# Four cross-attention layers on eight cores: a new order of all engines, later small loads, and the wide projection in four parts

**Profile.** One profiled execution on the slowest core, in us unless ns is written; L12 is line 12 of the kernel. 1 busy time (PEld: TensorE's weight loads), 2 busy tenths in 40 slices (PEclk: granted clock), 3 DMA queues, 4 the chain that ended last, 5 costly groups with the idle time before them and its releaser, 6 DMA issues.

```text
span 148.4 us, 4192 instructions; the slowest of 8 cores (144.7 to 148.4 us)
## 1 busy us (share of the span) xinstructions
PE 126.3 (85%) x1701; PEld 95.7 (64%) x1710; DVE 105.5 (71%) x206; ACT 84.9 (57%) x161; POOL 62.2 (42%) x65
## 2 busy tenths in 40 slices
...
GB/s 92 182 268 332 333 280 284 322 341 335 353 265 223 320 184 0 4 0 0 121 24 7 0 0 4 0 4 0 2 4 7 0 4 0 4 0 4 2 38 35
DMA packets 5223, 16.27 MB, mean 110 GB/s; under 512 B 722, under 2 KB 980, under 8 KB 5204
## 3 DMA queue, kind: packets, MB, share of 16 engines
...
HBM read 15.73 MB, written 0.26 MB: 108 GB/s over the span
## 4 chain that ended last, share of the span: by engine, by line
PE 69%; DMA 13%; DVE 10%; issue 4%; ACT 2%; SPq 1%; POOL 0%; DVEq 0%; POOLq 0%
PE ring L484 28%; DMA staging<-weights 13%; PE ring L737 8%; PE expo_bank L679 7%; PE mix_bank L718 7%; PE ring L490 7%; PE ring L727 3%; DVE shift_in_False L984 2%; PE max_banks L659 2%; PE expo_bank L688 2%; PE max_banks L643 1%; DVE o_rows L1024 1%; DVE w_o_lo L881 1%; PE max_banks L646 1%; PE max_banks L652 1%
## 5 line engine op out<-in xcount | busy, mean ns | idle before, releaser
L1110 POOL TENSOR_TENSOR expo_lo<-expo,expo_hi 128x512 f16<-128x512 f32 x23 | 28.6, 1256 | 33.5 <-ACT expo_hi L842 19.1
L834 ACT ACTIVATE expo<-expo_bank 128x512 f32<-128x512 f32 x32 | 18.4, 598 | 11.5 <-PE expo_bank L688 11.4
L484 PE MATMUL ring<-ctx_t_hi,w_k_hi 128*128 128x256 f16 x64 | 17.5, 273 | 0.8 <-DVE w_k_lo L881 0.8
L1073 POOL TENSOR_TENSOR w_v_lo<-staging,w_v_hi 128x1024 bf16<-128x1024 f32 x4 | 9.9, 2470 | 18.9 <-ACT w_v_hi L749 18.9
L484 PE MATMUL ring<-ctx_t_hi,w_k_lo 128*128 128x256 f16 x64 | 17.4, 273 | 0.0
L484 PE MATMUL ring<-ctx_t_lo,w_k_hi 128*128 128x256 f16 x64 | 17.4, 272 | 0.0
L484 PE MATMUL ring<-w_v_hi,ctx_t_hi 128*128 128x512 f16 x32 | 12.9, 403 | 3.8 <-DVE keys_lo L861 3.6
L842 ACT ACTIVATE expo_hi<-expo_bank 128x512 f16<-128x512 f32 x26 | 15.6, 605 | 0.0
L484 PE MATMUL ring<-w_v_hi,ctx_t_lo 128*128 128x512 f16 x32 | 12.9, 403 | 0.5
L490 PE MATMUL ring<-staging 128*128 128x256 f32 x32 | 9.8, 475 | 3.7 <-DMA staging<-weights 3.7
L984 DVE TENSOR_REDUCE shift_in_True<-max_banks 128x8 f32<-128x1024 f32 x8 | 9.7, 1219 | 2.8 <-PE max_banks L646 2.8
...
## 6 DMA issues: line engine op xcount, KB each, us to landing
...
tokens<-token_ids ACTq DMA_DIRECT2D x2, 0.1 KB
```

What stands on the lines that cost most here:

```text
L484: mm = nc.tensor.matmul(dst, lhs(a, c), rhs(b, c), start=c == 0 and a + b == 0, stop=c == chunks - 1 and a == 1)
L834: nc.scalar.activation(expo[:, n % P_LANES, :], expo_bank[n % 2][:, :], ACT.Exp).then_inc(exped, 1)
L1073: op = nc.gpsimd.tensor_tensor(lo, src, hi, ALU.subtract)
L1110: nc.gpsimd.tensor_tensor(lo, expo[:, n % P_LANES, :], hi, ALU.subtract).then_inc(split_pool, 1)
```

**Starting point.**

| | before |
|---|---|
| time, median (range) | 150.48 us (150.17 to 151.05) |
| time of the profiled execution | 150.16 us |
| its span, slowest core (core 0) | 148.4 us |
| spans of cores 0 to 7 | 148.4, 147.6, 144.7, 147.5, 146.9, 146.0, 145.4, 145.0 us |
| mean granted TensorE clock, cores 0 to 7 | 0.977, 0.977, 1.000, 0.988, 0.977, 0.987, 1.000, 0.987 |
| PE busy, core 0 | 126.3 us (85%) |
| DVE, ACT, POOL busy, core 0 | 105.5, 84.9, 62.2 us |
| chain that ended last, by engine | PE 69%, DMA 13%, DVE 10%, issue 4%, ACT 2% |
| low half of one exponent tile on POOL (128x512) | x23, 1256 ns each |
| loads issued: x_rows, norm weights, biases | 256 KB, 2 KB, 256 KB |
| DMA busy share and rate, 20 to 30 us, core 0 | 0.91, 293 GB/s |

**Computes.**

```python
def _L0_xattn_ref(hidden_states, encoder_hidden_states, mask_A, mask_B, Wq, Wk, Wv, Wo, bo, ...):   # L3 is the same
    q = hidden_states @ Wq                   # 256 x 1024
    k = encoder_hidden_states @ Wk           # 512 x 1024
    v = encoder_hidden_states @ Wv
    ...
    logits = jnp.einsum('bhqd,bhkd->bhqk', q, k) * scale
    ...                                      # col_bias: -20 (1 - mask) in the columns of four tokens
    probs = jax.nn.softmax(logits + col_bias[None, None, :, :], axis=-1)
    out = jnp.einsum('bhqk,bhkd->bhqd', probs, v)
    ...
    return out @ Wo + bo + residual

def _L1_xattn_ref(x, cond, wq, wk, wv, wo, norm_w):                                               # L2 is the same
    xn = rmsnorm(x, norm_w)
    ...                                      # grouped attention: wq 256 x 256, wk and wv 512 x 64
    return residual + out @ wo

x = _L0_xattn_ref(x, ctx_2048, ...)
x = _L1_xattn_ref(x, ctx_2048, ...)
x = _L2_xattn_ref(x, ctx_2048, ...)
x = _L3_xattn_ref(x, ctx_2048, ...)
```

**Change tried.** All four lists of `ORDER` are replaced; the diff below shows the parts of them that matter most. `X_ROWS_AFTER` goes from piece 11 (last piece of Wv of layer 0) to piece 15 (last piece of Wo of layer 0), so `x_rows`, `norm_weights` and `out_bias` are issued four pieces later. The first part of the wide output projection, which took tiles 0 to 3, becomes two parts of two tiles each (`proj0`, `proj1`). POOL makes 25 low halves of exponent tiles instead of 23 (in layer 3 all eight instead of six) and five more low halves of weight or context pieces, the context's (`prep.3`) among them; DVE makes so many fewer, and three more high halves of pieces. `PIECES` is only wrapped otherwise. In a list, `round.12` to `round.15` are kg and vg (the grouped key and value weights) and the two pieces of Wo of layer 0; `keys.0.2` empties the bank of keys of layer 0, unit 2.

```diff
 ORDER = {
     "pe": """
...
-        keys.0.0 keys1.0.2 keys2.0.2 keys3.0.2 keys1.0.3 keys2.0.3 keys3.0.3 keys.0.2 score.0.0.0 keys.0.3 vals1.0.0.0 vals2.0.0.0
-        vals1.0.1.0 vals2.0.1.0 shift.0.0.0 vals3.0.1.0 score.0.0.1 expo.0.0.0 vals.0.1.0 vals1.0.0.1 vals3.0.0.0 shift.0.0.1
...
-        expo.3.1.1 mix.3.1.0.1 proj2.3.0 proj.3.0 mix.3.1.1.0 turno.3.1.0 mix.3.1.1.1 turno.3.1.2 turno.3.1.3 proj1.3.1 proj2.3.1
-        proj.3.1
+        keys.0.0 keys1.0.3 keys2.0.3 keys1.0.2 keys3.0.3 keys2.0.2 score.0.0.0 vals1.0.0.0 keys3.0.2 keys.0.3 shift.0.0.0 keys.0.2
+        expo.0.0.0 vals2.0.0.0 vals1.0.1.0 vals2.0.1.0 score.0.0.1 vals3.0.1.0 vals.0.1.0 vals1.0.1.1 shift.0.0.1 vals3.0.0.0
...
+        turno.3.0.3 proj0.3.0 mix.3.1.0.1 turno.3.0.2 proj1.3.0 turno.3.1.0 mix.3.1.1.0 proj2.3.0 proj.3.0 mix.3.1.1.1 proj0.3.1
+        turno.3.1.2 turno.3.1.3 proj1.3.1 proj2.3.1 proj.3.1
     """,
     "act": """
...
-        round.11 keys.0.0 round.12 round.13 round.14 keys.0.2 round.15 keys.0.3 round.16 shift.0.0.0 round.17 expo.0.0.0.0
...
+        query.0.0 query.0.3 round.4 round.6 query.0.2 round.7 query.0.1 round.8 keys.0.1 keys.0.0 round.10 round.9 bias.0 round.11
+        round.12 round.13 keys.0.3 keys.0.2 round.14 expo.0.0.0.0 expo.0.0.0.1 exphi.0.0.0.1 exphi.0.0.0.0 vals.0.1.0 round.17
...
     "dve": """
-        extras.c extras.0 extras.3 prep.3 extras.q query.0.1 query.0.2 prep.5 prep.4 prep.6 query.0.0 query.0.3 keys.0.1 prep.9
-        prep.7 keys.0.0 prep.11 prep.14 keys.0.2 score.0.0.0 keys.0.3 prep.15 prep.16 score.0.0.1 vals.0.1.0 shift.0.0.1 expo.0.0.0.1
...
+        extras.c extras.0 extras.q extras.3 round.3 query.0.0 query.0.3 round.5 prep.5 prep.4 query.0.2 query.0.1 prep.7 prep.8
+        keys.0.1 keys.0.0 prep.10 prep.9 score.0.0.0 shift.0.0.0 keys.0.3 keys.0.2 prep.14 score.0.0.1 round.15 prep.15 vals.0.1.0
...
     "pool": """
-        ones.0 ones.1 ones.3 prep.8 prep.10 prep.12 front.0.0 prep.17 front.0.1 prep.13 prep.21 expo.0.0.1.0 expo.0.0.1.1 prep.23
-        expo.0.1.0.1 expo.0.1.0.0 prep.28 expo.0.1.1.0 expo.0.1.1.1 rms.1.0 prep.26 prep.18 rms.1.1 expo.1.0.0.0 expo.1.0.0.1 prep.30
...
+        prep.3 ones.0 ones.1 ones.3 prep.6 prep.11 prep.12 prep.13 expo.0.0.0.1 prep.17 expo.0.0.0.0 expo.0.1.0.0 prep.23 prep.21
+        front.0.0 prep.20 expo.0.1.0.1 front.0.1 expo.0.1.1.0 rms.1.0 prep.28 prep.19 prep.22 rms.1.1 expo.1.0.0.1 prep.24
...
-PARTS = {"keys": ("keys1", "keys2", "keys3", "keys"), "vals": ("vals1", "vals2", "vals3", "vals"), "proj": ("proj1", "proj2", "proj")}
-PROJ_TILES = {"proj1": (0, 4), "proj2": (4, 6), "proj": (6, 8)}
+PARTS = {"keys": ("keys1", "keys2", "keys3", "keys"), "vals": ("vals1", "vals2", "vals3", "vals"), "proj": ("proj0", "proj1", "proj2", "proj")}
+PROJ_TILES = {"proj0": (0, 2), "proj1": (2, 4), "proj2": (4, 6), "proj": (6, 8)}
...
-X_ROWS_AFTER = max(j for j, p in enumerate(PIECES) if p == ("v", 0))
+X_ROWS_AFTER = 15
```

More of the change, by code:

```diff
@@ L68 @@
     "pe": """
-        masks.0 query.0.1 query.0.2 query.0.0 bias.0 query.0.3 keys1.0.1 keys2.0.1 keys3.0.1 keys.0.1 keys1.0.0 keys2.0.0 keys3.0.0
-        keys.0.0 keys1.0.2 keys2.0.2 keys3.0.2 keys1.0.3 keys2.0.3 keys3.0.3 keys.0.2 score.0.0.0 keys.0.3 vals1.0.0.0 vals2.0.0.0
-        vals1.0.1.0 vals2.0.1.0 shift.0.0.0 vals3.0.1.0 score.0.0.1 expo.0.0.0 vals.0.1.0 vals1.0.0.1 vals3.0.0.0 shift.0.0.1
-        vals.0.0.0 vals2.0.0.1 expo.0.0.1 score.0.1.0 vals3.0.0.1 vals.0.0.1 mix.0.0.0.0 vals1.0.1.1 shift.0.1.0 mix.0.0.0.1
@@ L73 @@
[L73 to L84, removed]
@@ L85 @@
-        expo.3.1.1 mix.3.1.0.1 proj2.3.0 proj.3.0 mix.3.1.1.0 turno.3.1.0 mix.3.1.1.1 turno.3.1.2 turno.3.1.3 proj1.3.1 proj2.3.1
-        proj.3.1
+        masks.0 query.0.0 bias.0 query.0.3 query.0.2 query.0.1 keys1.0.1 keys2.0.1 keys3.0.1 keys.0.1 keys1.0.0 keys2.0.0 keys3.0.0
+        keys.0.0 keys1.0.3 keys2.0.3 keys1.0.2 keys3.0.3 keys2.0.2 score.0.0.0 vals1.0.0.0 keys3.0.2 keys.0.3 shift.0.0.0 keys.0.2
+        expo.0.0.0 vals2.0.0.0 vals1.0.1.0 vals2.0.1.0 score.0.0.1 vals3.0.1.0 vals.0.1.0 vals1.0.1.1 shift.0.0.1 vals3.0.0.0
@@ new lines @@
+        expo.0.0.1 vals2.0.1.1 score.0.1.0 vals.0.0.0 vals3.0.1.1 vals.0.1.1 shift.0.1.0 expo.0.1.0 mix.0.0.0.0 vals1.0.0.1
+        vals2.0.0.1 vals3.0.0.1 score.0.1.1 mix.0.0.0.1 vals.0.0.1 small.1 mix.0.0.1.0 turno.0.0.0 small.2 mix.0.0.1.1 shift.0.1.1
+        expo.0.1.1 turno.0.0.1 mix.0.1.0.0 proj0.0.0 proj1.0.0 mix.0.1.0.1 proj2.0.0 proj.0.0 mix.0.1.1.0 turno.0.1.0 mix.0.1.1.1
+        turnx.1.0 turno.0.1.1 proj0.0.1 query.1.0 proj1.0.1 proj2.0.1 score.1.0.0 proj.0.1 keys1.3.0 shift.1.0.0 expo.1.0.0
@@ new lines @@
+        score.1.0.1 keys2.3.0 keys3.3.0 keys.3.0 turnx.1.1 shift.1.0.1 expo.1.0.1 mix.1.0.0 query.1.1 keys1.3.2 keys2.3.2 score.1.1.0
+        vals1.3.1.0 keys3.3.2 vals2.3.1.0 shift.1.1.0 keys.3.2 score.1.1.1 expo.1.1.0 mix.1.0.1 vals3.3.1.0 vals.3.1.0 turno.1.0.0
+        shift.1.1.1 expo.1.1.1 proj.1.0 mix.1.1.0 keys1.3.3 keys2.3.3 keys3.3.3 mix.1.1.1 keys.3.3 turno.1.1.0 vals1.3.0.1
+        vals2.3.0.1 turnx.2.0 vals3.3.0.1 vals.3.0.1 proj.1.1 query.2.0 vals1.3.0.0 vals2.3.0.0 score.2.0.1 turnx.2.1 vals3.3.0.0
@@ new lines @@
+        vals.3.0.0 shift.2.0.1 expo.2.0.1 score.2.0.0 query.2.1 vals1.3.1.1 shift.2.0.0 expo.2.0.0 score.2.1.0 vals2.3.1.1 mix.2.0.1
+        shift.2.1.0 expo.2.1.0 score.2.1.1 vals3.3.1.1 mix.2.0.0 vals.3.1.1 turno.2.0.0 shift.2.1.1 expo.2.1.1 proj.2.0 mix.2.1.0
+        turnx.3.0 keys1.3.1 keys2.3.1 keys3.3.1 keys.3.1 mix.2.1.1 query.3.0.0 turno.2.1.0 query.3.0.1 score.3.0.0 proj.2.1
+        shift.3.0.0 turnx.3.1 expo.3.0.0 score.3.0.1 query.3.1.0 shift.3.0.1 expo.3.0.1 mix.3.0.0.0 score.3.1.0 query.3.1.1
@@ L87 @@
+        mix.3.0.0.1 shift.3.1.0 expo.3.1.0 mix.3.0.1.0 score.3.1.1 turno.3.0.0 mix.3.0.1.1 shift.3.1.1 expo.3.1.1 mix.3.1.0.0
+        turno.3.0.3 proj0.3.0 mix.3.1.0.1 turno.3.0.2 proj1.3.0 turno.3.1.0 mix.3.1.1.0 proj2.3.0 proj.3.0 mix.3.1.1.1 proj0.3.1
+        turno.3.1.2 turno.3.1.3 proj1.3.1 proj2.3.1 proj.3.1
     """,
     "act": """
-        round.3 query.0.1 round.4 round.5 query.0.2 round.6 bias.0 query.0.0 round.7 round.8 query.0.3 round.9 keys.0.1 round.10
-        round.11 keys.0.0 round.12 round.13 round.14 keys.0.2 round.15 keys.0.3 round.16 shift.0.0.0 round.17 expo.0.0.0.0
@@ L91 @@
[L91 to L102, removed]
@@ L103 @@
-        turno.3.1.2 turno.3.1.3
+        query.0.0 query.0.3 round.4 round.6 query.0.2 round.7 query.0.1 round.8 keys.0.1 keys.0.0 round.10 round.9 bias.0 round.11
+        round.12 round.13 keys.0.3 keys.0.2 round.14 expo.0.0.0.0 expo.0.0.0.1 exphi.0.0.0.1 exphi.0.0.0.0 vals.0.1.0 round.17
+        shift.0.0.1 expo.0.0.1.0 expo.0.0.1.1 exphi.0.0.1.0 vals.0.0.0 exphi.0.0.1.1 shift.0.1.0 vals.0.1.1 expo.0.1.0.0
+        exphi.0.1.0.0 expo.0.1.0.1 round.21 round.23 vals.0.0.1 exphi.0.1.0.1 small.1 turno.0.0.0 shift.0.1.1 small.2 expo.0.1.1.0
@@ new lines @@
+        turno.0.0.1 expo.0.1.1.1 exphi.0.1.1.0 exphi.0.1.1.1 round.24 front.1.0 round.28 turno.0.1.0 turnx.1.0 turno.0.1.1 round.22
+        query.1.0 round.18 round.25 shift.1.0.0 front.1.1 expo.1.0.0.0 exphi.1.0.0.0 expo.1.0.0.1 exphi.1.0.0.1 turnx.1.1 keys.3.0
+        expo.1.0.1.0 exphi.1.0.1.0 query.1.1 expo.1.0.1.1 exphi.1.0.1.1 round.29 shift.1.1.0 round.27 keys.3.2 expo.1.1.0.0
+        expo.1.1.0.1 exphi.1.1.0.1 turno.1.0.0 vals.3.1.0 expo.1.1.1.0 exphi.1.1.1.0 expo.1.1.1.1 exphi.1.1.1.1 front.2.0 keys.3.3
@@ new lines @@
+        turno.1.1.0 turnx.2.0 vals.3.0.1 round.30 front.2.1 query.2.0 turnx.2.1 vals.3.0.0 expo.2.0.1.0 expo.2.0.1.1 exphi.2.0.1.1
+        query.2.1 shift.2.0.0 expo.2.0.0.0 expo.2.0.0.1 exphi.2.0.0.1 expo.2.1.0.0 exphi.2.1.0.0 expo.2.1.0.1 exphi.2.1.0.1
+        turno.2.0.0 vals.3.1.1 expo.2.1.1.0 expo.2.1.1.1 exphi.2.1.1.0 turnx.3.0 exphi.2.1.1.1 keys.3.1 query.3.0.0 turno.2.1.0
+        query.3.0.1 shift.3.0.0 turnx.3.1 expo.3.0.0.0 expo.3.0.0.1 exphi.3.0.0.0 query.3.1.0 expo.3.0.1.0 expo.3.0.1.1 exphi.3.0.1.1
@@ L104 @@
+        exphi.3.0.1.0 query.3.1.1 shift.3.1.0 expo.3.1.0.0 exphi.3.1.0.0 expo.3.1.0.1 exphi.3.1.0.1 turno.3.0.0 expo.3.1.1.0
+        turno.3.0.3 exphi.3.1.1.0 expo.3.1.1.1 turno.3.0.2 exphi.3.1.1.1 turno.3.1.0 turno.3.1.2 turno.3.1.3
     """,
     "dve": """
-        extras.c extras.0 extras.3 prep.3 extras.q query.0.1 query.0.2 prep.5 prep.4 prep.6 query.0.0 query.0.3 keys.0.1 prep.9
-        prep.7 keys.0.0 prep.11 prep.14 keys.0.2 score.0.0.0 keys.0.3 prep.15 prep.16 score.0.0.1 vals.0.1.0 shift.0.0.1 expo.0.0.0.1
@@ new lines @@
+        keys.0.1 keys.0.0 prep.10 prep.9 score.0.0.0 shift.0.0.0 keys.0.3 keys.0.2 prep.14 score.0.0.1 round.15 prep.15 vals.0.1.0
+        score.0.1.0 vals.0.0.0 round.16 round.19 prep.16 expo.0.0.1.1 vals.0.1.1 mix.0.0.0.0 round.20 expo.0.0.1.0 vals.0.0.1
+        mix.0.0.0.1 score.0.1.1 mix.0.0.1.0 small.1 mix.0.0.1.1 turno.0.0.0 mix.0.1.0.0 turno.0.0.1 small.2 mix.0.1.0.1 proj.0.0
```

(14 more changed lines are left out.)

7 lines of the change are left out of this document (5 added, 2 removed).

**Predicted.** TensorE (PE), busy 85% of the span, was taken as the bound. 148.4 - 3.0 - 2.0 - 0.7 + 1.0 = 143.7, raised to 145.1, with 1.8 us between span and time gave 146.9 us, range 144.3 to 149.9.

**Outcome.** Change in run time: -6.3%.

The kernel after takes 140.43 us (median of 4 runs, 140.22 to 141.93) against 150.38 us for the kernel before in the same runs: a ratio of 0.937, 95% interval 0.932 to 0.942, so 9.95 us faster. Some executions of any kernel here run at a lower clock on some cores and take longer (one of the kernel before took 164.70 us, with four cores at 0.82 to 0.85), and every ratio leaves these out.

A forecast was written before the change was run, and what follows sets the result against it.

The forecast's parts named there:

- the 1.0 us added for stops by POOL: Allowance for new stops from POOL's some 13 us of extra work, dense between 45 and 60 us.
- the 1.4 us added for cores without the large stop: Sum raised from 143.7 to 145.1 us for cores that had no 3.6 us stop in the start.
- PE is the bottleneck, and its stops in the start set the slowest core: Whole kernel: PE busy 85% of the span; the slowest core's largest stop, 3.6 us, lies in the start.
- The keys bank was held by a landing, Wo's, worth 3 us of stop and 2 us of clock: Start, core 0: ACT rounds Wo before emptying a keys bank; new order returns 3 us of stop, 2 us of clock.
- The later loads let kg, vg and Wo land 1.5 us earlier: Start: 0.5 MB at some 300 GB/s no longer goes ahead of these weights, so they land about 1.5 us earlier.
- Cores without that stop have nothing to gain, so all should end near 144 to 146 us: Across cores: core 2, without the stop, spans 144.7 us; the start no longer separates cores, all end near 144 to 146.
- Two tiles of projection ahead of the last transposes hide 0.7 us: Tail: two last-projection tiles fill PE's wait for normalised rows, hiding a quarter of 2.76 us, 0.7 us.
- POOL pays, with 1 us of new stops, at worst 4 us: POOL, 45 to 60 us: some 13 us more work, 1 us of new stops allowed; the rival has 4 us.
- The rival, a POOL so full that PE stops near 55 us: Around 55 us: POOL stops PE by 4 us and lowers the clock, time 151.5 us; slower was given 0.12.

**Why the prediction missed.**

The measured gain is 9.95 us; 3.5 us were forecast. The direction was right and the size was not.

The main cause of the measured outcome is that the new order takes stops of PE out of two stretches of about equal weight. The start (to the end of layer 0) is 3.9 us shorter on the mean of the cores and 6.2 us on the slowest, and layer 1 is 3.3 us shorter on the mean and 2.9 us on core 0; layer 3 gives 1.2 us. For layer 1 the cause is shown: with three subtractions put back from POOL to DVE, its stretch goes from 24.7 to 27.2 us on cores 0 and 1 and to 28.6 to 28.8 us on the others, and DVE's work in it from 19.6 to 23.6 us. In the start the new order removes two kinds of stops of PE. Two cores of before waited 2.9 and 3.6 us for the low half of the keys, behind Wo's rounding and subtraction; the other six waited 2.0 to 3.8 us for a low half of Wk, a subtraction on DVE that took 3.15 us or more instead of 1.22 while POOL subtracted. In the kernel after these waits are at most 0.2 and 0.4 us. For each there is a test: with Wo's rounding and subtraction put back ahead of the keys banks, in the new order with the loads early again, layer 0 ends at 66.4 instead of 64.2 us on the mean; and in an old order with the roundings behind the keys, moving one subtraction from POOL to DVE made that subtraction of Wk 1.22 us on all cores and the end of layer 0 71.8 to 68.9 us.

Term by term, from the slowest core of before (148.4 us) to the slowest of after (138.3 us): the start gave 5.8 us where 5.0 were reckoned; layer 1 gave 2.9 us and layer 2 0.1 us, for which there was no term; layer 3 gave 1.2 us where 0.7 were reckoned; and neither the 1.0 us added for stops by POOL nor the 1.4 us added for cores without the large stop was paid.

Step by step:

- *PE is the bottleneck, and its stops in the start set the slowest core.* Right, but incomplete. In layer 1 of before, each of PE's waits (0.9 + 0.9 + 0.8 + 0.2 us on core 0) was released by DVE, which was busy for 23.2 of 27.6 us. The sum had no term for this stretch. This is the step that failed by most: 2.9 us on core 0, about 2 us of it PE's idling and 1 us work that moved into the start.
- *The keys bank was held by a landing, Wo's, worth 3 us of stop and 2 us of clock.* The bank and the size of the stop are right, the landing is not: on core 0 ACT waited 3.10 us for kg and 0.17 us for Wo. Wo's rounding and subtraction, put back ahead of the keys in the new order, make PE wait 1.5 to 3.7 us for the low half of the keys and cost 2.2 us of layer 0 on the mean of the cores. The 2 us of clock are about right for core 0: up to the end of layer 0 PE was busy 56.7 us on it and 53.6 to 55.0 us on the three cores that stayed at 1.00. But the clock does not fall with every such stop: with that place put back it fell on one core of eight in the profiled execution, on four and five in two others. And the place was not enough to mend the kernel before: with the roundings moved behind the keys alone it took 154.66 us, with one colliding subtraction also moved 150.38 us, with the scores ahead too 152.62 us. Each time the stop went to the next stage that stood behind the same preparations on DVE (the row maxima, then the normalising).
- *The later loads let kg, vg and Wo land 1.5 us earlier.* Small in the time: alone they gave 0.6% on the kernel before (149.47 us). There they did more than was expected of them: the stop for the low half of the keys was gone on seven cores and 0.9 us on one, yet every core still waited 1.5 to 3.5 us for the low half of Wk. Undone in the kernel after they cost 0.7 us (141.17 against 140.43 us), within the scatter of those runs.
- *Cores without that stop have nothing to gain, so all should end near 144 to 146 us.* Wrong. Core 2 was taken as a floor, though it had a wait of 2.0 us of its own and the same slow layers 1 and 3. Core 2 went from 144.7 to 138.3 us: 2.1 us in the start, 2.9 in layer 1, 0.1 in layer 2, 1.2 in layer 3. Raising the sum from 143.7 to 145.1 us on that ground made it worse.
- *Two tiles of projection ahead of the last transposes hide 0.7 us.* Right in kind, a little low: written as three parts again, layer 3 took 22.6 instead of 21.7 us, so 1.0 us.
- *POOL pays, with 1 us of new stops, at worst 4 us.* Wrong in sign for the whole. POOL did get 10.3 us more (some 13 were reckoned), but behind the first 10 us none of PE's waits has POOL as its releaser on any core, and the work that left DVE was the gain of layer 1.

The rival, a POOL so full that PE stops near 55 us, did not come: layer 0 ends at 62.7 to 64.6 us on all cores.

What stays open: 2.2 us of the start's 3.9 us are tied to one place in the new order, the rest to the order as a whole. That fewer of DVE's subtractions collide with POOL's is the likely rest. Up to the end of layer 0 DVE is busy 48.0 to 49.0 us on all cores of after, against 49.2 and 49.5 us on the two cores of before whose Wk subtraction took 1.22 us, and 50.9 to 52.4 us on the six where it took 3.15 us or more; in the kernel after no single subtraction of a weight piece there takes over 2.2 us. But what this is worth was measured only in the old order (2.9 us on the mean), and not in the new one. The lists of after up to the end of layer 0, with those of before behind them, kept the start (64.2 us) and lost it in layer 1 (29.6 to 32.0 us), for a time of 150.24 us. So the start's gain did not hold with the old lists behind it; how much of that is the seam between the two and how much the old order was not separated.
